# Keys and values of the second attention drawn between the first maxima, and four masks by a minimum

### Which function is being tuned?

```python
x = x + tanh(g_xattn[0]) * L0_xattn(layernorm(x), ctx, ctx, mask, ...)      # masked scores, softmax, values
x = x + tanh(g_ffn[0])   * L0_ffn(layernorm(x), ...)
x = x + tanh(g_xattn[1]) * L1_xattn(layernorm(x), ctx, Wqkv, Wqkv_aux, ...) # keys and values of ctx by Wqkv_aux, and own ones
...
# L0: scores = where(mask == 0, -big, q k^T / sqrt(8)); probs = softmax(scores); out = (probs v) Wo + bo
# L1: keys and values of the context do not depend on x
```

### Which lines change?

The keys and values of the second attention are no longer steps of groups 1 and 2. Their matmuls run in seven pieces, through banks 6 and 7, ahead of named steps (`FORWARD`): four pieces of values and keys among the maxima, one at the first row, one at the first exponentials. ScalarE copies them out before its list of steps begins. The loads and stackings on SyncE are reordered, the dummy matmuls at the start are made fewer, and two copies of ScalarE go ahead of the tokens' copy. In the last head group the first four chunk pairs get no mask matmuls; a table `bounds` (the exponential of the turned mask rows plus 80) is made once, and VectorE takes the minimum of it and the exponentials before they are weighed.

```diff
+MASKED = [(GROUPS - 1, cp) for cp in range(4)]
...
+            if layer == 0 and k > 0 and mine[k - 1][1:] in MASKED:
+                steps.append(("mask_probs",) + mine[k - 1][1:])
             steps.append(step)
...
-KEEPERS = {(0, "max", 0, 0, 0): 6, (0, "row", 0): 11, (0, "exp", 0, 0): 2, (0, "max", 2, 0, 0): 3, (0, "exp", 1, 2): 1,
+FORWARD = {(0, "max", 0, 2, 0): (0, 0, 2), (0, "max", 0, 3, 0): (0, 2, 4), (0, "max", 0, 0, 1): (0, 4, 8),
+           (0, "max", 0, 2, 1): (1, 0, 1), (0, "max", 0, 3, 1): (1, 1, 2), (0, "row", 0): (2, 0, 2), (0, "exp", 0, 0): (3, 8, NCH)}
+KEEPERS = {(0, "max", 0, 0, 0): 4, (0, "max", 0, 1, 0): 2, (0, "max", 0, 1, 1): 2, (0, "row", 0): 5, (0, "max", 2, 0, 0): 3, (0, "exp", 1, 2): 1,
...
+            def forward(use):
+
+                if use not in FORWARD:
+                    return
+                block, first, last = FORWARD[use]
+                if first in (0, 8):
+                    if block == 0:
+                        pe.wait_ge(sem("first_values_copied"), 1)
+                        pe.wait_ge(sem("context1_loaded"), 16)
+                    else:
+                        pe.wait_ge(sem("forward_copied"), block)
+                if block in (1, 2):
+                    for i in range(first, last):
+                        k0 = (2 * (block - 1) + i) * KQ
+                        m = mm(bank(6 + i, D, KQ), W["ka1"], ctxT[:, k0:k0 + KQ])
+                    complete = last == 2
+                else:
+                    for c in range(first, last):
+                        k = c % 8
+                        m = mm(bank(6 + k // 4, ROWS[c], BANK)[:, k % 4 * D:k % 4 * D + D], ctxT[:, c * CK:c * CK + ROWS[c]],
+                               W["va1"])
+                    complete = last in (8, NCH)
+                if complete:
+                    m.then_inc(sem("forward_drawn"), 1)
...
-                if layer == 0:
+                by_matmul = layer == 0 and (g, c // 2) not in MASKED
+                if by_matmul:
                     mm(o, mask_rows[:, key0:key0 + r], bc(identb[0:T, 0:T], [T, GH, T], 1), stop=False)
...
-                        keep_clock(KEEPERS.get(use, 2 if (layer, g) == (0, 0) else 0), s)
+                        keep_clock(KEEPERS.get(use, 0), s)
+                        forward(use)
...
-                        ring.after_emptied(pe, (layer,) + step[1:])
+                        if layer == 0 and step[2:] in MASKED:
+                            pe.wait_ge(sem("probs_masked"), MASKED.index(step[2:]) + 1)
+                        else:
+                            ring.after_emptied(pe, (layer,) + step[1:])
...
-                    elif kind == "keys1":
-                        if step[1] == 0:
-                            pe.wait_ge(sem("context1_loaded"), 16)
-                        keys(1, step[1], "act")
-                    elif kind == "values1":
-                        values(1, step[1])
...
+            pe.wait_ge(sem("mask_rows_placed"), 1)
+            s = ring.fill(pe, ("mask_turned",), "act")
+            for c in range(8):
+                m = mm(bank(s + c // 4, CK, GW)[:, c % 4 * T:(c % 4 + 1) * T], mask_rows[:, c * CK:(c + 1) * CK], identb[0:T, 0:T])
+            m.then_inc(ring.full, 1)
             attention(0)
...
-                        act.activation(keys1[:, k0:k1].rearrange(pair, a=2), slot(s, D, KQ), ACT.Identity,
-                                       bias=W["bka1"][:, 0:1])
-                        i = act.activation(kparts[:, 0, k0:k1].rearrange(pair, a=2), slot(s, D, KQ), ACT.Identity,
-                                           bias=W["bka1"][:, 0:1])
-                        taken(i)
+                            act.wait_ge(sem("forward_copied"), 3)
+                        act.copy(kparts[:, 0, k0:k1], keys1[:, k0:k1]).then_inc(sem("keys1_part0"), 1)
...
-            copy_tokens(0)
-            act.dma_start(mask_rows_in, A["mask_rows"]).then_inc(sem("mask_rows_loaded"), 16)
...
             for r, part in enumerate(QUERY_PART):
+                if r == 2:
+                    copy_tokens(0)
+                    act.dma_start(mask_rows_in, A["mask_rows"]).then_inc(sem("mask_rows_loaded"), 16)
...
+            act.wait_ge(sem("log_bound_set"), 1)
+            s = ring.take(act, ("mask_turned",), "act")
+            taken(act.activation(bounds[0:CK, :, :].rearrange("p (a c) q -> p a (c q)", a=2), slot(s, CK, GW), ACT.Exp,
+                                 bias=log_bound[0:CK, :]))
+            act.wait_ge(sem("forward_drawn"), 1)
+            copy_values(1, 0)
+            act.wait_ge(sem("mask_rows_placed"), 1)
+            for half in range(2):
+                act.wait_ge(sem("forward_drawn"), half + 2)
+                act.activation(keys1[:, half * 2 * KQ:(half + 1) * 2 * KQ].rearrange("p (a k) -> p a k", a=2), slot(6, D, KQ),
+                               ACT.Identity, bias=W["bka1"][:, 0:1]).then_inc(sem("forward_copied"), 1)
+            act.wait_ge(sem("forward_drawn"), 4)
+            copy_values(1, 1)
             attention(0)
...
+                    elif kind == "mask_probs":
+                        _, g, cp = step
+                        if (g, cp) == MASKED[0]:
+                            ring.after_emptied(dve, ("mask_turned",))
+                        ring.after_emptied(dve, (0, "exp", g, cp))
+                        part = P3[0:CK, (6 * g + cp) % PROBS, :, :].rearrange("p a (h q) -> p a h q", h=GH)
+                        dve.tensor_tensor(part, part, bounds[0:CK, 2 * cp:2 * cp + 2, :].unsqueeze(2).broadcast_to([CK, 2, GH, T]),
+                                          ALU.min).then_inc(sem("probs_masked"), 1)
...
             load("first", "first_loaded")
-            for half in range(2):
-                for part in range(3):
+            load("context1", "context1_loaded")
+            for part in range(3):
+                for half in range(2):
                     sp.wait_ge(sem("keys0_part%d" % part), half + 1)
                     stack_keys0(0, half * 2 * KQ, (half + 1) * 2 * KQ, part, "early_keys_stacked_%d" % half)
             for part in range(3):
                 stack_keys0(1, 0, S2, part, "late_keys_stacked")
             sp.wait_ge(sem("padding_set"), 1)
-            load("context1", "context1_loaded")
```

More of the change, by code:

```diff
@@ L304, in flamingo @@
         basis = sb("basis", [D, D])
+        bounds = sb("bounds", [128, 8, T], BF16)
+        log_bound = sb("log_bound", [128, 1])
         basis_v2 = mask_words[:, 0:H * COUNTED].rearrange("p (h d) -> p h d", h=H)
@@ L447, in stack_queries, with keys, values @@
                     m.then_inc(ring.full, 1)
-            def keys(layer, half, by):
-                s = ring.fill(pe, ("keys%d" % layer, half), by)
+            def keys(half):
+                s = ring.fill(pe, ("keys0", half), "dve")
                 for i in range(2):
                     k0 = (2 * half + i) * KQ
-                    m = mm(bank(s + i, D, KQ), W["ka1"] if layer else keys0_weights[:, :], ctxT[:, k0:k0 + KQ])
+                    m = mm(bank(s + i, D, KQ), keys0_weights[:, :], ctxT[:, k0:k0 + KQ])
                 m.then_inc(ring.full, 1)
-            def values(layer, half):
-                if (layer, half) == (0, 0):
+            def values(half):
+                if half == 0:
                     pe.wait_ge(sem("accumulators_set"), 1)
@@ L461, in values @@
                 else:
-                    s, full = ring.fill(pe, ("values%d" % layer, half), "act"), ring.full
+                    s, full = ring.fill(pe, ("values0", half), "act"), ring.full
                 for k, c in enumerate(range(8) if half == 0 else range(8, NCH)):
                     m = mm(bank(s + k // 4, ROWS[c], BANK)[:, k % 4 * D:k % 4 * D + D],
-                           ctxT[:, c * CK:c * CK + ROWS[c]], W["va1" if layer else "v0"])
+                           ctxT[:, c * CK:c * CK + ROWS[c]], W["v0"])
                 m.then_inc(full, 1)
+            def forward(use):
[21 more added lines that the diff above has]
+                    m.then_inc(sem("forward_drawn"), 1)
             def columns2(c):
@@ L484, in scores @@
                     m = mm(o[:, k * 2 * T:(k + 1) * 2 * T], stack[0:rows, pair, key0:key0 + r],
-                           queries[0:rows, pair, :], start=layer == 1, stop=True)
+                           queries[0:rows, pair, :], start=not by_matmul, stop=True)
                 return m
@@ L552, in attention @@
                         d = drawn + probs.index(step[1:])
[L553 to L557, removed]
+                        if layer == 0 and g == 0 and step[3] == 0:
+                            ring.after_emptied(pe, ("values0", 1))
+                            pe.wait_ge(sem("forward_copied"), 4)
                         if GROUPS * layer + g >= 2 and source == "exp" and step[3] == 0:
@@ L675, in _ @@
                 pe.wait_ge(sem("context_loaded_%d" % half), 16)
-                keys(0, half, "dve")
+                keys(half)
             stack_queries(0)
```

(43 more changed lines are left out.)

### What does the profiler show before the change?

One profiled execution on the slowest core, in us unless ns is written; L12 is line 12 of the kernel. 1 busy time (PEld: TensorE's weight loads), 2 busy tenths in 40 slices (PEclk: granted clock), 3 DMA queues, 4 the chain that ended last, 5 costly groups with the idle time before them and its releaser, 6 DMA issues.

```text
span 312.2 us, 5902 instructions; the slowest of 8 cores (310.1 to 312.2 us)
## 1 busy us (share of the span) xinstructions
PE 291.9 (93%) x2247; PEld 177.2 (57%) x2247; DVE 208.7 (67%) x502; ACT 174.2 (56%) x357; POOL 118.1 (38%) x150
## 2 busy tenths in 40 slices
PE   7979998999998999999989899999799999999996
PEld 3734665665654546566644364544455666556696
DVE  4667886547546578887746458999999940346552
ACT  4911455566646535546755656899857924144272
POOL 4152929542841858907963594000000000011120
PEclk9989999999999999999999999999999999999999
DMA  7457599613000100000000000000000000488000
GB/s 151 166 144 172 119 369 289 138 47 98 2 0 2 20 0 2 2 3 3 2 0 2 0 0 0 2 0 2 0 0 2 0 0 2 87 245 302 0 3 7
DMA packets 10519, 18.60 MB, mean 60 GB/s; under 512 B 3180, under 2 KB 8984, under 8 KB 9980
## 3 DMA queue, kind: packets, MB, share of 16 engines
q1 hardware_dynamic: 10238, 17.62, 20.0%
q10 hardware_dynamic: 254, 0.61, 0.6%
HBM read 13.59 MB, written 0.05 MB: 44 GB/s over the span
## 4 chain that ended last, share of the span: by engine, by line
PE 65%; DVE 22%; ACT 5%; issue 4%; SPq 2%; DMA 2%; POOL 1%; DVEq 0%; POOLq 0%; ACTq 0%
PE psum L417 61%; DVE M L1946 5%; DVE arena L1959 3%; DVE tops L1623 2%; DVE mask_words L1618 2%; SPq L2165 2%; DVE queries L1655 1%; DMA pack_tokens<-in_tokens 1%; POOL row_stat L1382 1%; ACT arena L1295 1%; DVE hl L1651 1%; PE psum L580 1%; DVE high L1650 1%; DMA arena<-arena 1%; PE psum L423 1%
## 5 line engine op out<-in xcount | busy, mean ns | idle before, releaser
L1112 ACT ACTIVATE arena<-psum 121x800 f32<-121x800 f32 x40 | 33.5, 838 | 45.6 <-PE psum L417 45.6
L1382 POOL TENSOR_TENSOR row_stat<-row_stat,exponents 100x1 f32<-100x1 f32 x9 | 4.9, 545 | 106.7 <-DVE row_stat L1569 106.7
L1618 DVE CUSTOM_DVE_ANT_0 mask_words<-psum,mask_words 100x722 bf16<-100x722 f32 x32 | 28.4, 906 | 15.4 <-PE psum L417 15.3
L417 PE MATMUL psum<-qeff,xkT 128*121 128x400 f32 (+2 forms) x104 | 36.9, 505 | 0.9 <-ACT arena L1295 0.9
L417 PE MATMUL psum<-arena 121*9 121x100 f32 (+4 forms) x888 | 37.3, 252 | 0.0
L417 PE MATMUL psum<-arena,queries 96*100 96x361 bf16 (+1 forms) x144 | 33.0, 322 | 4.4 <-DMA arena<-arena 2.0
L1458 POOL TENSOR_TENSOR rk<-n,exponents 121x16 f32<-121x16 f32 x12 | 35.1, 2924 | 1.0
L417 PE MATMUL psum<-arena,ctxn 121*128 121x400 f32 (+1 forms) x96 | 34.1, 502 | 0.7 <-ACT arena L1307 0.7
L417 PE MATMUL psum<-select,identb 128*128 128x480 bf16 x127 | 32.9, 375 | 0.9 <-DVE tops L1623 0.4
L1295 ACT ACTIVATE arena<-psum,kbias,rk 121x100 f32<-121x100 f32 x88 | 29.7, 444 | 6.9 <-PE psum L417 6.9
L417 PE MATMUL psum<-queries,arena 104*121 104x200 bf16 (+3 forms) x200 | 30.4, 252 | 1.0 <-DVE queries L1655 1.0
(11 more groups left out here) (414 smaller groups left out, 469.6 us busy)
## 6 DMA issues: line engine op xcount, KB each, us to landing
arena<-in_expert_W SPq DMA_DIRECT2D x2, 2048.0 KB, 15.7
arena<-arena SPq DMA_DIRECT2D x18, 180.5 KB, 3.8
pack_layer<-in_layer SPq DMA_DIRECT2D x1, 2757.0 KB, 16.7
pack_layer<-in_layer SPq DMA_DIRECT2D x1, 1681.5 KB, 10.2
arena<-arena SPq DMA_DIRECT2D x12, 90.2 KB, 2.2
ctxT<-in_ctxT SPq DMA_DIRECT2D x2, 361.0 KB, 6.1
pack_layer<-in_layer SPq DMA_DIRECT2D x1, 696.5 KB, 19.5
ctxn<-in_ctx SPq DMA_DIRECT2D x1, 665.5 KB
```

The lines of the kernel that those rows point to most:

```text
L417: return pe.matmul(o, l, r, start=start, stop=stop, skip_group_check=True)
L1112: taken(act.activation(P3[0:CK, d % PROBS, :, :], slot(s, CK, GW), ACT.Exp))
L1382: pool.tensor_tensor(row_stat[0:T, 1:2], row_stat[0:T, 0:1], exponents[0:T, 0, 0:1], ALU.pow).then_inc(sem("deviation_inverted"), 1)
L1618: last = dve.tensor_tensor_reduce(masked[:, n % 2, :, :], slot(s, T, KQ), mask_rows[:, k0:k0 + 2 * KQ].rearrange("p (a k) -> p a k", a=2), ...
```

### How fast was the old version?

| | before |
|---|---|
| time, median of 3 | 314.76 us (312.78 to 314.9) |
| profiled execution: time / span | 314.2 us / 312.2 us |
| TensorE matmul busy | 291.9 us (93%) |
| VectorE busy | 208.7 us (67%) |
| ScalarE busy | 174.2 us (56%) |
| chain that ended last | TensorE 65%, VectorE 22%, ScalarE 5% |

### What was predicted before the run?

TensorE was taken to bound the first attention except at its start. Gains of 2.0 (keys), 3.2 (values) and 1.2 (minima) less 1.5 at the start gave 4.9 us, hence 310.0 us, between 306.5 and 313.5.

### Faster or slower?

New time over old: 1.006, so slower.

The changed kernel takes 316.44 us (median of 14 runs, 315.47 to 318.23), against 314.4 us for the kernel before in the same runs; the ratio is 1.006, with an interval of 1.0044 to 1.0076. It became slower by 0.6%, where 310.0 us had been forecast. A few runs of these kernels, the one before among them, took 318 to 352 us because cores of a die showed a lower granted clock; the medians count them, the ratios and their intervals do not.

The account below looks back on a forecast made before the run.

Parts of the forecast that it names:

- TensorE is the bound through the first attention, except at its start: First attention: TensorE sets the time, except at the start, where the first maxima wait for the stacked keys.
- 2.0 us from the keys in group 1: Group 1: taking the second attention's key matmuls out was to gain 2.0 us, nearly all from their second half.
- the first half of the keys: Group 1, where VectorE's maxima and statistics already set the pace: removing these key matmuls was to give almost nothing.
- 3.2 us from the values in group 2: Group 2: taking out the second attention's value matmuls, with ScalarE's 1.01 us copy behind the first, was to gain 3.2 us.
- 1.2 us from the minima in the last group: Last group: eight mask matmuls left out, 1.4 us, less a small delay by VectorE's four minima, was to gain 1.2 us.
- 1.5 us lost at the start: Start: copies ordered by part make the first half's four maxima wait for the second half; net loss 1.5 us.
- The fewer dummy matmuls at the start: Start: counted, with a somewhat earlier start of the key parts, against the loss there; no size of its own.
- The lower clock: Start: VectorE's eight maxima at about 0.85 us each were to follow at 20 us, partly at this clock.
- the way to 317 us: TensorE idles until 20 us, lower clock, first row 6 us later, minima delay last group: 317 us; slower given 0.08.

### Why was the prediction wrong?

The forecast was 310.0 us, faster; the change made the kernel slower, 316.44 against 314.4 us. The main cause is TensorE's clock. The change takes matmuls away from stretches in which TensorE then waits, and lets it wait longer at the start; after these waits the granted clock falls to half, on every core at least once, on the slowest at three places. With dummy matmuls put into the same waits, and nothing else changed, all eight cores of the profiled execution stood at a mean clock of 1.000 and the kernel took 311.65 us, 4.8 us less. The slowest cores of these two kernels (spans of 314.3 and 309.7 us) differ by 1.5 us up to the first row of shifts, 0.7 in group 1, 1.0 in group 2 and 1.5 behind the last heads. The 1.0 us is not the lower clock itself: a multiplication of VectorE took 1.75 us instead of 0.73, behind an operation of GpSimd that it did not meet in that way when the clock held.

How much the drops cost is read from the timed runs of the changed kernel. The medians of its cores' spans are 309.8 us at a mean clock of 0.994, 311.3 at 0.989, 312.7 at 0.984 and 314.4 at 0.978: about 1.5 us for each step. A drop can count for two steps: the slowest core of the profiled execution stood at half the clock from 19 to 25 us, but in group 1 only from 53 to 56 us. The slowest of eight cores decides, and in 12 of 14 runs it stood at 0.978. In the runs of the kernel before beside the experiments most cores had the full clock (median 310.7 us) and the slowest was usually one that fell once, at 0.994 or 0.995 (medians 312.6 and 312.9 us).

Step by step:

- **TensorE is the bound through the first attention, except at its start.** That held for group 2, and failed for group 1 and at the last heads. In group 1 VectorE's maxima and statistics set the pace from 44.70 to 51 us; without the key matmuls TensorE waits there (0.38, 0.42 and 1.35 us) and loses its clock. The prediction knew that VectorE sets the pace at the first half of the keys, and counted its removal as worth almost nothing; that it would open a wait was left out.
- **2.0 us from the keys in group 1.** 1.6 us at the full clock (16.55 instead of 18.18 us). But in the changed kernel the clock falls here on all eight cores, and the group takes 17.3 to 18.8 us on them, so that the drop eats 0.7 us of the gain on the slowest core, and nearly all of it or more on the other seven.
- **3.2 us from the values in group 2.** 2.8 us at the full clock (15.05 instead of 17.83 us): right in mechanism, a little too large. In the changed kernel the group takes 15.4 to 16.1 us, the difference being the multiplication of VectorE named above.
- **1.2 us from the minima in the last group.** 0.6 us. The minima take 1,030 ns each, as forecast, but VectorE is then busy almost without a break up to the heads at 89.2 us, and becomes the bound; TensorE waits 0.76 us for it, and on four of eight cores runs at the lower clock behind that, which costs these cores 1.5 us (27.7 instead of 26.2 us from the last heads to the next row). With the masks by matmul again the kernel took 316.12 us, no difference that the intervals separate.
- **1.5 us lost at the start.** The mechanism was right, the size was not: about 3 us at the full clock, 3.8 us from the slowest core before to the slowest after, whose clock is 0.50 at 20 to 25 us. With only the copies put back into the order by half, the first row came at 26.17 us on a core at the full clock there, instead of 28.2 us or later, and the kernel took 313.71 us. The fewer dummy matmuls at the start, counted as help, were the opposite: with four of them ahead of the first maxima TensorE waits 2.42 us and the clock falls on five of eight cores; with fifteen it waited 0.84 us and the clock held.
- **The lower clock.** It was named for the start alone, as part of a loss and as the way to 317 us; that the emptied stretches of group 1 and of the last heads would lose it was put at nothing. This is the step that turned the sign: at the full clock the same ledger still gives a gain, 1.63 + 2.78 + 0.57 - 3.04 = 1.94 us, and the spans of cores at the full clock agree (median 310.7 us before, 309.0 with the dummies). The forecast had counted 4.9, so the mis-sized terms took 3 us of it, and the clock, with what followed from it, the rest and 2 us more. The kernel with the dummies is faster than the one before by 0.9%, more than 1.94 us, because the slowest core of the kernel before usually fell once too.

### What carries over to other kernels?

Work taken off TensorE is worth its time only where TensorE was the engine waited for. Where another engine sets the pace, the time turns into idleness, and here a few such waits of 0.4 to 2.4 us halved the clock for what came next, at about 1.5 us and more each. So after taking matmuls away look at the granted clock of every core before anything else, and fill the new waits. And an order of copies that lets one half finish first may be worth more than one that serves both evenly: put back alone, it gained 2.7 us here.

### What did the runs show of the hardware that was not expected?

One program, on eight cores, spread from 309.9 to 314.3 us in one execution, and the mean granted clock alone put the cores in order: a ladder with steps of about 1.5 us. The metric takes the slowest core, so a drop that only some cores show still costs nearly its full price.

A small multiplication of VectorE took 1.75 us in the changed kernel, on the slowest core, where a longer operation of GpSimd had begun just before it (0.57 us in group 1 of the same core):

```profile
59.19 3.40 POOL L1512 TENSOR_TENSOR mB<-M,arena 128x722 f32<-128x722 f32 x2 [0.18 <-POOL ctxn L1473]
59.42 1.75 DVE L1702 TENSOR_TENSOR queries<-hl,pack_tokens 32x400 bf16<-32x400 bf16 x1
```

The Trainium skill (SBUF — State Buffer, "SBUF: two separate sides") says that a VectorE operation with two inputs in SBUF and a GpSimd operation that reads SBUF exclude each other for the whole of the one that began first. The trace agrees: the first of the two GpSimd operations takes 1.55 us and ends at about 60.7 us, and VectorE ends at 61.17, about its usual 0.57 us behind. TensorE waits 1.13 us for it. With the dummy matmuls the two meet the other way round, on core 2:

```profile
56.27 0.73 DVE L1706 TENSOR_TENSOR queries<-hl,pack_tokens 32x400 bf16<-32x400 bf16 x1
...
56.75 3.20 POOL L1516 TENSOR_TENSOR mB<-M,arena 128x722 f32<-128x722 f32 x2 [0.18 <-POOL ctxn L1477]
```

So it is on all eight cores there (0.73 or 0.74 us), while in the changed kernel the multiplication took 1.03 us on four cores and 1.75 to 1.79 us on the others, and group 2 was longer by the same amounts. That the dropped clock brought the two together is argued from this; no run moved the GpSimd operation alone.
